# Transposing x on TensorE, half-size first loads, and the cross-attention mask as an operand row, in a two-layer decoder kernel

### What does this kernel compute?

```python
# L0: RMS norm, 16 heads of 64, keys and values from the context
normed = x * rsqrt(mean(x * x, -1) + 1e-6) * norm_w
q, k, v = normed @ wq, context @ wk, context @ wv          # 512 -> 1024
x = x + softmax(q @ k.T) @ v @ wo                          # per head
# SA (keys from x), then CA (keys from the context): 16 heads of 32, with biases
s = q @ k.T / sqrt(32)
s = where(mask == 0, -1e9, s)          # SA: 256 x 256 mask; CA: a mask over keys only
x = layernorm(x + softmax(s) @ v @ wo.T + bo) * g + b      # 1 / sqrt(var + 1e-5)
# FFN: 512 -> 2048 -> 512
x = layernorm(x + relu(x @ w1.T + b1) @ w2.T + b2) * g + b
```

### Which lines change?

- x is no longer loaded transposed. Two PE jobs per batch element (`in0.0` and so on, eight 128 x 128 transposes for each element) take it from the residual's copy; ACT and DVE apply the norm weight while they split it. The input `acts` becomes `contexts`.
- The first four pieces are loaded as two halves, each with a semaphore of its own, and the first piece is now k0, before the context cT0. The load order is new.
- In CA, the score product has a 97th row: ones on the query side, and 0 or -1e30 per key on the key side, written by DMA. The factor 1/sqrt(32) is folded into CA's query weights and bias. DVE's pass there becomes one maximum over 128 x 512, and ACT reads the scores with a scale of 1.
- Nine pieces, marked in the plan (`%`: hi and lo both on POOL, `&`: hi on POOL and lo on DVE), get their hi part on POOL rather than on ACT.
- The whole PLAN is laid anew; its first lines are shown.

```diff
+SCORE_SCALE = 32.0 ** -0.5
...
-FIRST_LOADS = "p0 p1 cols p2 p3 p4 x0 p5 p6 p7 x1"
+FIRST_LOADS = "p0a p1a p0b p1b cols p2a p2b x0 x1 p3a p3b p4 p5 p6 p7"
...
-*cT0 *k0 f0 f1 *q0 *xT0 k0a k0b *v0 rms0 rms1 f2 q0a sumsq0 q0b v0a *xT1 v0b f3
+*k0 *cT0 f0 rms0 *q0 f1 k0a k0b in0.0 in0.1 *v0 q0a sumsq0 rms1 q0b v0a v0b in1.0 f2 f3 in1.1
 s0 *cT1 *k1
-s1 sumsq1 q1a e0 q1b k1a e1 t0 k1b
+s1 q1a sumsq1 e0 rep0 q1b k1a e1 k1b t0
...
-DVE_LO = {entry(token)[1] for token in PLAN.split() if token[0] == "*"}
+DVE_LO = {entry(token)[1] for token in PLAN.split() if token[0] in "*&"}
+POOL_HI = {entry(token)[1] for token in PLAN.split() if token[0] in "%&"}
+
+SCALED = {("q", UNIT[i]) for i in range(NI) if ITEMS[i][0] == CA}
+MASK_ROW = 96
+CA0 = [layer for layer, _, _ in ITEMS].index(CA)
...
+        def wait_piece(eng, p, half):
+
+            _, loaded, n = stage_of(p)
+            if PIECES[p] in SPLIT and half == 0:
+                eng.wait_ge(s_first_half[p], 16)
+            else:
+                eng.wait_ge(loaded, n)
...
+                part = {"a": slice(0, PIECE // 2), "b": slice(PIECE // 2, PIECE), None: slice(0, PIECE)}[half]
+                sp.dma_start(place[:, part], src[:, part]).then_inc(s_first_half[p] if half == "a" else loaded, 16)
...
+            def load_mask_row(i):
+
+                row = slice(MASK_ROW, MASK_ROW + 1)
+                src = mask_raw[row, ITEMS[i][2], :].bitcast(F32).unsqueeze(1).to_broadcast([1, 8, S])
+                sp.dma_start(pack_view(i)[row, 1, :, :].bitcast(F32), src).then_inc(s_mask_row[i % 2], 16)
...
+                elif e[:2] == ("mask", CA):
+                    sp.wait_ge(s_one, 1)
+                    wait_from(sp, s_scores, G0[CA0 - 4])
+                    one_row = ones[MASK_ROW:MASK_ROW + 1, :].unsqueeze(1).to_broadcast([1, 8 * S // P, P])
+                    for n in range(2):
+                        into = pack[MASK_ROW:MASK_ROW + 1, n, 0:8 * S].bitcast(F32)
+                        sp.dma_start(into.rearrange("p (m t) -> p m t", t=P), one_row).then_inc(s_one_row, 16)
+                    sp.wait_ge(s_mask, B + 1)
+                    load_mask_row(CA0)
+                    load_mask_row(CA0 + 1)
...
-                    if i < 2 and kind != "v":
-                        raw.append(("xT" if kind == "q" else "cT", b))
+                    if i < 2 and kind == "k":
+                        raw.append(("cT", b))
+                    transposed = layer == SA or layer == CA and kind == "q" or i < 2 and kind == "q"
...
                     _, layer, b, n2 = name
-                    if layer == SA:
+                    if layer == L0:
+                        pe.wait_ge(s_x[b], 16)
...
+                rows = MASK_ROW + 1 if layer == CA else MASK_ROW
+                if j == 0 and layer == CA:
+                    pe.wait_ge(s_one_row, 32)
+                    pe.wait_ge(s_mask_row[i % 2], 16 * (1 + (i - CA0) // 2))
...
-                    mm = pe.matmul(into, pk[0:96, 0, slot, t * P:(t + 1) * P], pk[0:96, 1, slot, :],
+                    mm = pe.matmul(into, pk[0:rows, 0, slot, t * P:(t + 1) * P], pk[0:rows, 1, slot, :],
...
-                if name[0] == "xT":
-
-                    act.wait_ge(s_cols, 16)
-                    for c in range(KC):
-                        sl = slice(c * UF, (c + 1) * UF)
-                        ins = act.activation(hi[:, sl], raw[:, sl], ACT.Copy, scale=cols_sb[:, COL_NW + c:COL_NW + c + 1])
-                        if name in SPLIT and c == 1:
-                            ins.then_inc(s_whi, 1)
-                else:
-                    if name in SPLIT:
-                        act.activation(hi[:, 0:PIECE // 2], raw[:, 0:PIECE // 2], ACT.Copy).then_inc(s_whi, 1)
-                    rest = slice(PIECE // 2 if name in SPLIT else 0, PIECE)
-                    ins = act.activation(hi[:, rest], raw[:, rest], ACT.Copy)
+                if name in SPLIT:
+                    act.activation(hi[:, 0:PIECE // 2], raw[:, 0:PIECE // 2], ACT.Copy).then_inc(s_whi, 1)
+                    wait_piece(act, p, 1)
+                rest = slice(PIECE // 2 if name in SPLIT else 0, PIECE)
+                ins = act.activation(hi[:, rest], raw[:, rest], ACT.Copy,
+                                     scale=SCORE_SCALE if name in SCALED else 1.0)
...
+                elif kind == "xT" and name[1] == L0:
+                    act.wait_ge(s_cols, 16)
+                    for c in range(2):
+                        ins = act.activation(xT_dest(name)[0][:, c, :], bank[:, c * S:(c + 1) * S], ACT.Copy,
+                                             scale=norm_weight(2 * name[3] + c))
...
-                                   scale=rstd[:, b, t:t + 1] if layer == L0 else -1.0,
+                                   scale=rstd[:, b, t:t + 1] if layer == L0 else -1.0 if layer == SA else 1.0,
...
+                        piece_hi(p)
...
+            def piece_hi(p):
+                name = PIECES[p]
+                raw, loaded, n = stage_of(p)
+                pool.wait_ge(loaded, n)
+                wait_place_free(pool, name)
+                pool.tensor_copy(piece_dest(name)[0], raw).then_inc(s_whi_pool, 1)
...
+                elif kind == "xT" and name[1] == L0:
+                    hi, lo = xT_dest(name)
+                    for c in range(2):
+                        ins = dve.scalar_tensor_tensor(out=lo[:, c, :], in0=bank[:, c * S:(c + 1) * S],
+                                                       scalar=norm_weight(2 * name[3] + c), in1=hi[:, c, :],
+                                                       op0=ALU.mult, op1=ALU.subtract)
...
+            def convert_mask_row():
+
+                dve.wait_ge(s_m, 16 * (B + 1))
+                row = mask_raw[MASK_ROW:MASK_ROW + 1, 0:B, :]
+                dve.tensor_scalar(row.bitcast(F32R), row, 0.0, MASKED, ALU.is_equal, ALU.mult).then_inc(s_mask, 1)
...
+                if layer == CA:
+                    dve.tensor_reduce(neg_max[:, hb, :], two(bank), AX.X, ALU.max, negate=True).then_inc(s_max, 1)
+                    return
...
-        acts = np.stack([np.stack([by_rows(m[b].T, KC) for m in (x, c)]) for b in range(B)])
+        contexts = np.stack([by_rows(c[b].T, KC) for b in range(B)])
```

More of the change, by code:

```diff
@@ L139 @@
[L139 to L170, removed]
@@ L186 @@
-y4 +w1.7
-y5 ln3.rsqrt h6b h7a ln3.scale h7b
-y6 ffn1.0 ffn1.1
[L189 to L196, removed]
+s3 *q1 t1 v1a e2 a0 e3 v1b *v1 inv0 t2
+s4 *k2
+s5 m0.0 e4 k2a a1 t3 +v2 e5 k2b q2a q2b t4 m0.1 a2 *wo1 a3 nv0
+s6 +wo0 k3a k3b out0 v2a
+s7 e6 v2b a4 wo0.0 e7 t5
+s8
+s9 inv1 *q2 t6 e8 wo0.1 q3a e9 q3b *q3 a5 t7
+s10 v3a
+s11 m1.0 t8 e10 a6 v3b a7 m1.1 t9 nv1 *v3 t10 a8 k4a e11 k4b
@@ new lines @@
+s12 a9 m2.0 out1 q4a inv2
+s13 q4b a10 e12 e13 t11 wo1.0 rep1 q5a t12
+s14
+s15 a11 q5b wo1.1 e14 a12 t13 e15 m2.1 rep2 %k3 nv2 v4a t14 v4b a13
+s16
+s17 a14 m3.0 e16 k5a out2 k5b t15 rep3 inv3 e17 wo2.0 wo2.1
+s18 a15 *wo2
+s19 t16 k6a m3.1 e18 e19 k6b t17 nv3
+s20
+s21 t18 rep4 e20 e21 out3 a16 %cT2.0 q6a q6b a17 t19
+s22 inv4
+s23 a18 v5a e22 a19 t20 v5b m4.0 wo3.0 e23 t21 wo3.1 m4.1
+s24 a20 a21 nv4 out4
+s25 m5.0 q7a e24 t22 +q4 q7b e25 v6a t23 v6b *q5 *wo3 a22 k7a inv5 rep5 k7b
+s26 zero0.0 wo4.0 wo4.1 e26
@@ new lines @@
+s27 a23 m5.1 nv5 e27 t24 out5 v7a t25 v7b
+s28
+s29 e28 wo5.0 +k4 wo5.1 a24 t26 a25 inv6 e29 sa0.0 sa0.1 rep6 t27 a26 zero0.1 t28 *v4 m6.0 rep7
+s30 q8a q8b k8a e30
+s31 k8b m6.1 a27 nv6 t29 out6 t30 a28 v8a e31 mask.sa0 v8b +v5 +k5 a29 wo6.0 inv7
+s32 m7.0 t31 wo6.1
+s33 e32 q9a +wo4 zero1.0 e33
+s34 q9b a30
+s35 e34 a31 m7.1 t32 nv7 k9a
+s36 e35 out7 k9b t33 zero1.1 e36 t34 a32
+s37 wo7.0
+s38 %wo5 e37 a33 wo7.1 t35 a34
+s39 e38 t36 e39 v9a
+s40 v9b
+s41 e40 inv8 t37 a35 a36 sa1.0 sa1.1 e41
+s42 t38 a37 t39 q10a e42
@@ new lines @@
+s43 m8.0 q10b t40 a38 m8.1 a39 res.sa0 e43
+s44 nv8 t41 k10a e44 a40
+s45 out8 k10b t42 t43 e45 a41 wo8.0
+s46 t44 e46
+s47 mask.sa1 a42 *q6 a43 e47 rep8 wo8.1 t45 rep9 a44 inv9 +k6 v10a
+s48 v10b %v6 t46 t47 m9.0 a45
+s49 e48 k11a k11b m9.1 a46 a47 nv9 e49
+s50 t48 q11a
+s51 out9 t49 e50 q11b a48
+s52 e51 t50 e52 wo9.0
+s53 wo9.1
+s54 a49 e53 ln0.stats t51 ln0.center
+s55 a50 *q7 v11a t52 e54 a51 v11b e55
+s56 k12a t53
+s57 m10.0 ln0.rsqrt e56 res.sa1 t54 a52 ln0.scale k12b e57
+s58 t55 t56 inv10 a53 a54
@@ new lines @@
+s59 e58 ca0.0 ca0.1 rep10 a55 e59 mask.ca0
+s60 a56 t57 m10.1 t58 e60 nv10
+s61 q12a q12b a57 out10
+s62 v12a e61 t59 v12b e62
+s63 t60 *k7 a58 wo10.0 inv11 a59 e63 t61
+s64 wo10.1 m11.0 +v7 e64 t62 rep11
+s65 %wo6 a60 q13a
+s66 e65 a61 q13b k13a t63
+s67 e66 k13b a62 t64 res.ca0 a63 m11.1 nv11 t65 v13a e67 out11
+s68 %cT2.1 a64 v13b t66
+s69 e68 wo11.0 e69 wo11.1 a65 ln1.stats
+s70 t67 t68 ln1.center
+s71 a66 e70 k14a ln1.rsqrt t69
+s72 a67 ln1.scale k14b e71 res.ca1 t70 a68 e72 a69
+s73 rep12 ca1.0 t71 ca1.1 a70 inv12 e73
@@ new lines @@
+s74 m12.0 t72 v14a %w1.0
+s75 a71 e74 m12.1 v14b nv12 a72 e75
+s76 t73 t74
+s77 e76 q14a out12 rep13 q14b e77 a73 t75 t76
+s78 +w2.0 e78
```

(153 more changed lines are left out.)

77 lines of the change are left out of this document (11 added, 66 removed).

### What does the profiler show before the change?

One profiled execution on the slowest core, in us unless ns is written; L12 is line 12 of the kernel. 1 busy time (PEld: TensorE's weight loads), 2 busy tenths in 40 slices (PEclk: granted clock), 3 DMA queues, 4 the chain that ended last, 5 costly groups with the idle time before them and its releaser, 6 DMA issues.

```text
span 433.5 us, 9123 instructions; the slowest of 8 cores (431.1 to 433.5 us)
## 1 busy us (share of the span) xinstructions
PE 421.2 (97%) x3190; PEld 395.2 (91%) x3190; DVE 331.2 (76%) x777; ACT 303.0 (70%) x776; POOL 124.2 (29%) x163
## 2 busy tenths in 40 slices
PE   8999999999999999999999999999999999999993
PEld 8999999999998999999999999898889889999893
DVE  2798876787978788887999799988998665444027
ACT  3679687579675688898878886988899754332240
POOL 0235222003010435044070075314472422405000
PEclk9999999999999999999999999999999999999998
DMA  7935321440411076517760648045561541000002
GB/s 212 312 110 170 123 98 50 110 159 2 147 54 45 21 174 198 121 48 151 189 163 0 147 114 239 2 130 163 133 196 43 191 146 50 0 2 2 0 12 87
DMA packets 18029, 46.75 MB, mean 108 GB/s; under 512 B 2752, under 2 KB 3520, under 8 KB 17984
## 3 DMA queue, kind: packets, MB, share of 16 engines
q1 hardware_dynamic: 17984, 46.17, 37.4%
HBM read 32.53 MB, written 1.05 MB: 77 GB/s over the span
## 4 chain that ended last, share of the span: by engine, by line
PE 78%; DVE 12%; DMA 4%; SPq 2%; issue 2%; ACT 1%; DVEq 0%; ACTq 0%
PE job L286 46%; PE out L834 8%; PE probsT L817 7%; PE scores L286 5%; PE probsT L286 4%; DMA rows_sb<-in_acts 3%; PE scores L785 3%; PE scores L807 2%; DVE scores L1212 2%; PE job L660 2%; DVE pT_lo L1225 2%; SPq L645 2%; DMA pack<-nat 1%; DVE x L1326 1%; DVE stats L1266 1%
## 5 line engine op out<-in xcount | busy, mean ns | idle before, releaser
L286 PE MATMUL job<-region,ring 128*128 128x256 f32 x960 | 125.8, 285 | 1.3 <-DVE region L1038 0.7
L286 PEld LDWEIGHTS job<-region,ring 128*128 128x128 f32 x960 | 118.7, 191 | 3.0 <-DVE nat L1157 0.7
L1048 POOL TENSOR_TENSOR ring<-stage,ring 128x1024 fp32r<-128x1024 f32 x25 | 60.3, 2421 | 69.8 <-ACT ring L906 69.7
L1225 DVE TENSOR_TENSOR pT_lo<-probsT,pT_hi 128x512 fp32r<-128x512 f32 x96 | 64.7, 682 | 8.0 <-ACT pT_hi L978 7.2
L978 ACT ACTIVATE pT_hi<-probsT 128x512 fp32r<-128x512 f32 x96 | 56.8, 601 | 15.6 <-PE probsT L817 8.1
L970 ACT ACTIVATE probs<-scores,neg_max 128x256 f32<-128x256 f32 x128 | 59.5, 476 | 6.3 <-DVE neg_max L1212 4.3
L817 PE MATMUL probsT<-ident,probs 128*128 128x128 f32 x384 | 56.3, 273 | 0.0
L1084 POOL COPY inv_rep<-inv_sum 128x512 f32<-128x512 f32 x16 | 12.8, 800 | 137.8 <-DVE inv_sum L1221 137.8
L1212 DVE CUSTOM_DVE_ANT_0 scores<-scores,mask_add 128x256 f32<-128x256 f32 x128 | 51.4, 441 | 0.1
L286 PE MATMUL job<-ring,region 128*128 128x256 f32 x384 | 51.2, 285 | 0.0
L286 PEld LDWEIGHTS job<-ring,region 128*128 128x128 f32 x384 | 47.7, 191 | 0.6 <-DVE nat L1157 0.2
(11 more groups left out here) (146 smaller groups left out, 738.4 us busy)
## 6 DMA issues: line engine op xcount, KB each, us to landing
stage<-in_w SPq DMA_DIRECT2D x47, 512.0 KB, 3.9
pack<-nat SPq DMA_DIRECT2D x96, 128.0 KB, 2.4
rows_sb<-in_rows SPq DMA_DIRECT2D x3, 768.0 KB, 7.4
stage<-in_acts SPq DMA_DIRECT2D x4, 512.0 KB, 4.9
rows_sb<-in_acts SPq DMA_DIRECT2D x2, 512.0 KB, 11.4
x<-in_x SPq DMA_DIRECT2D x2, 512.0 KB, 11.8
out<-x SPq DMA_DIRECT2D x4, 256.0 KB, 2.0
rows_sb<-in_w SPq DMA_DIRECT2D x1, 512.0 KB, 10.5
```

What stands on the lines that cost most here:

```text
L286: mm = pe.matmul(out, lhs[a], rhs[b], start=first and n == 0, stop=last and n == 2)
L1048: ins = eng.tensor_tensor(lo[:, rest], raw[:, rest], hi[:, rest], ALU.subtract)
L1225: dve.tensor_tensor(pT[1][:, g % 2, :, :], two(probsT_ps[g % 2]), pT[0][:, g % 2, :, :], ALU.subtract).then_inc(s_pT_lo, 1)
```

### What were the times without the change?

| | before |
|---|---|
| time, median of 3 runs | 435.07 us (434.77 to 435.88) |
| time of the profiled execution | 435.27 us |
| its span, slowest core | 433.5 us (all cores 431.1 to 433.5) |
| mean granted TensorE clock, all cores | 0.994 to 0.998 |
| PE busy | 421.2 us (97% of the span) |
| DVE busy | 331.2 us (76%) |
| ACT busy | 303.0 us (70%) |
| POOL busy | 124.2 us (29%) |
| chain that ended last, by engine | PE 78%, DVE 12%, DMA 4% |

### What was predicted before the run?

The prediction took PE to bound the kernel nearly everywhere. It summed 435.1 - 2 (start) + 2.4 (transposes) - 5 (DVE's relief in CA) - 0.5 (POOL and new order) to about 430 us, range 423 to 437 us.

### Did it help?

The edit cost 1.6% of the run time.

| | before | after |
|---|---|---|
| time | 434.99 us (434.77 to 435.88) | 442.62 us (441.50 to 443.05) |
| ratio | | 1.0161, 95% interval 1.0140 to 1.0181 |
| span of the profiled execution, slowest core | 433.5 us | 439.7 us |
| span, median of the eight cores | 432.5 us | 437.8 us |
| DVE busy | 331.2 us | 323.2 us |

The changed kernel is slower by 1.6%, which is 7.0 us.

A forecast was written before the change was run, and what follows sets the result against it.

The forecast's parts named there:

- The start was put at -2 us: Kernel start: k0's first products about 1.5 us earlier, two 512 KB loads and their splitting gone, q0 gaining less; -2 us.
- 2.4 us for the transposes: 16 new transposes on a full PE, at 0.15 us each, were to add 2.4 us.
- half loads would bring k0's products 1.5 us earlier: At the start, loading in halves was to make k0's first products ready about 1.5 us earlier.
- a third of 15 us of DVE's relief in cross-attention reaches the end, -5 us: Cross-attention: one maximum saves DVE 0.48 us for each of 32 heads, 15 us; a third reaches the end, -5 us.
- The sign of the term: DVE's relief in cross-attention was forecast to make the kernel faster, at -5 us.
- Nine hi parts on POOL and the new order, -0.5 us: Moving nine hi parts from ACT to POOL and the new order were put at -0.5 us together.
- The rival that the prediction named: DVE's relief stays off the path, transposes add 2.4 us, POOL delays weights: about 438 us; slower by over 0.3%, chance 0.18.
- POOL would delay weights: Part of the slower case: POOL, slow at both parts of a piece, delays weights PE waits for; no size of its own.

### Why was the prediction wrong?

The forecast was faster, 430 us; measured was 442.6 us against 435.0 us, 1.6% slower by the ratio.

**The start was put at -2 us, with 2.4 us for the transposes, and lost 4.3 us on the median core and 5.9 us on the slowest** (to the first head's scores). This is the main cause: with the old start put back (x loaded transposed, whole loads, the old first lines of the plan) the changed kernel took 438.06 us rather than 442.62 us, in ratios 1.0051 rather than 1.0161, so 4.8 of the 7.0 us lie there. The step that failed was to price 16 transposes at 0.15 us each of PE's time and to treat the rest of the start as gain. Their own time was about right (four in 0.60 us). What they cost is their place. They sit between the first key projection k0 and the first query projection q0, in the two PSUM banks that every job shares. Each bank must be drained by ACT and then DVE before the next job in it: 0.97 us of wait for k0's bank, then 0.35 and 0.64 us for the split of x's own transposes. q0's products began at 15.6 us on the median core, and at 13.7 us before. The same happens once more for the second batch element, just ahead of the first scores. That stretch, from the end of the first value projection's products, grew from 0.55 to 2.11 us. The Trainium skill (Trainium Kernel Development and Optimization, "Key Constraints") says that GPSIMD cannot access PSUM, so POOL, idle in that stretch, could not have helped with the draining; no run here shows it.

**The prediction said nothing of TensorE's clock.** PE idled for parts of 4 us between k0 and q0, and on two of eight cores the granted clock then stood at 0.50 for 3.4 us. 18 products took 3.87 us there and 2.38 us on a core that did not fall. The slowest core sets the time. With twelve fill matmuls moved into that gap, all eight cores kept the full clock at the start of the profiled execution and the kernel took 440.32 us, 2.1 us less by the ratios, of which the earlier first scores of the median core are 0.5 us.

**That half loads would bring k0's products 1.5 us earlier** was wrong. k0's start moved from 9.6 to 9.3 us on the median core, and on the slowest core ACT waited 2.96 us for k0's second half. With whole loads the first scores came at 24.38 us, and at 24.50 us with halves.

**That a third of 15 us of DVE's relief in cross-attention reaches the end, -5 us,** was the other failed step, and the 15 us failed before the third did. A head's pass was priced at two instructions of 442 ns and two accumulator reads of 139 ns, added up to 1.16 us. These spans overlap: one pass runs from 216.40 us to the start of the next work at 217.12 us, 0.72 us, and the single maximum that replaces it takes 0.60 us from start to start (two in 295.42 to 296.61 us). That is about 4 us for 32 heads. The kernel before with the mask row alone shows the same: DVE was busy for 330.1 us, against 333.7 us with only the accompanying move of two weight pieces to DVE. The fall from 331.2 to 323.2 us in the changed kernel is for the most part not the mask row's. Nor did PE have 5 us to give: in the two windows from 240 to 360 us it sat idle for 2.8 us in all (58.41 and 58.78 us busy of 60 each), so only waits hidden inside its busy time could have paid the rest.

The sign of the term was wrong too: the mask row alone in the kernel before took 437.98 us, 0.5% more. 0.3% of that is a side effect that the prediction did not see. With the scale folded into cross-attention's two query weight pieces, their lo parts went from POOL to DVE, and that move by itself took the kernel before to a ratio of 1.0030 (436.8 to 437.9 us): a split of 1.23 us stood in DVE's queue ahead of a head's maxima, and PE waited 1.55 us. The remaining 0.2% is not clear of noise (the two intervals overlap), but the traces point at waits on the mask row's side: from the second element's start in cross-attention to the FFN the median core's PE idled 1.46 us ahead of score products with the mask row, and 0.45 us with the two pieces moved alone, waiting for ACT to empty the score bank and for the packing DMAs. Ahead of the later packing DMAs the same queue now issues one for the mask row, 0.71 us. Which of the two waits costs more was not run apart.

**Nine hi parts on POOL and the new order, -0.5 us:** not separated. What the changed kernel keeps with the old start, 0.5%, is the same as the mask row alone in the old order, so together they come out near zero, give or take 0.2%.

**The rival that the prediction named,** about 438 us by the relief staying off the path and the transposes' 2.4 us, was right that DVE's relief would not reach the end, and named the transposes, but had their cost as throughput rather than as a chain. Its last term, that POOL would delay weights, was not run apart.

### What carries over to other kernels?

Price an operation moved onto a busy engine by what stands behind it: which buffer it takes, who must drain that, and what waits for the result. At the start of a kernel that chain is exposed even where the engine is busy 97% of the span. Price an instruction that goes away by the time from its start to the start of the next one, and not by its mean duration: four durations added up to 1.16 us where the engine was held for 0.72 us. Before counting relief of an engine, name the wait that ends last once it is gone, and check which engine's in-order queue the change lengthens elsewhere; one 1.23 us pass ahead of a head's maxima cost PE 1.55 us. Where the slowest of many cores is the metric, a gap that lets the clock fall on some of them is paid as if it fell on all.

### What did the runs show of the hardware?

The same program on eight cores split by the clock in one execution. Counted from its first product on, core 0's PE was busy for 4.67 of 6 us (8.92 to 14.92 us), core 1's for 4.67 us (10.01 to 16.01), core 6's for 4.68 us (10.60 to 16.60) and core 3's for 4.61 us (9.26 to 15.26), with the same waits of 0.97 or 0.98, 0.35 and 0.64 us on cores 0, 1 and 6. Yet only 3 and 6 fell to 0.50, and with whole loads it was cores 4, 6 and 7. So neither the waits nor the busy share alone said which core would fall. The old start is not safe either: in the kernel before with the two weight pieces moved, one core of eight waited 1.87 us ahead of its 24 query products, its granted clock stood at 0.50 from 14.7 us on, and they took 4.60 us instead of 3.17 us.

A short wait can come before such a fall in the middle as well. In the run with the fills moved, one core waited 1.82 us for a packing DMA in cross-attention, after 313 us, with its clock at 1.00 until then:

```profile
315.08 0.48 PE L857 MATMUL scores<-pack 97*128 97x256 f32 x2 [1.82 <-DMA pack<-nat]
```

And the window around it:

```profile
300.00:328.00 28.00, 25.15 (x183) 23.62 (x182) 24.74 (x47) 21.80 (x65) 15.79 (x22) 0.94 0.64 163
```

The window's mean clock of 0.94 over 28 us is a stretch of about 3.4 us at half clock (28 x 0.06 / 0.5). In all profiled executions seven cores waited 1.67 us or more between 312 and 318 us; three of them fell right behind it (after waits of 1.82, 1.92 and 2.31 us), and four did not, one after 2.15 us.

Smaller loads did not arrive faster. The four 256 KB halves of the weights had a median of 6.9 us from issue to landing, for 3.6 us in the 512 KB pieces of the whole run; these are loads of the crowded start, so the two differ in more than size.
